# Macaron block on eight cores: transposes by DMA, an earlier LayerNorm, interleaved first tiles, and seven quadrant products for the FFN's V

## The edit

- The LayerNorm's scaling moves from VectorE to ScalarE, statistics are taken two tiles ahead in the FFN, and up to six buffers take the loads. From tile 2 on DMA transposes in SBUF put the normalised rows into one of two `xT` buffers; the copies from PSUM go. The attention's gain and bias move to VectorE.
- The first two FFN tiles are interleaved: K0, K1, R0, V0, R1, V1, with K0, R0 and V0 ordered by chunks of the contraction, and their weights loaded in pieces.
- From the third tile on, the FFN's V is made from seven products of quadrants (56 matmuls) instead of eight (64), with sums of operands on VectorE ahead and sums of results behind; some results are read from PSUM while they accumulate.
- The residual sum of the FFN moves to GpSimd. The later weights are first cast to bf16 in DRAM and then loaded by ScalarE's queue.
- In the attention the diagonal blocks of QK come first, and the denominator is computed behind the first block of AV.

```diff
+SEVEN_FFN_V = True
+SEVEN_ATT_V = False
+PLAIN_TILES = 2
 
 
 def is_attn(p):
     return p if p < NT else p - NT
+def seven(p):
+    if is_attn(p):
+        return SEVEN_ATT_V
+    return SEVEN_FFN_V and p >= PLAIN_TILES
...
+def stats_tiles(p):
+
+    if p == 15:
+        return (16, 17)
+    if p == 8:
+        return ()
+    n = p + 1 if is_attn(p) else p + 2
+    return (n,) if n < NPOS else ()
...
+    def again(self, t, key, before):
+        return self._use(t, key, self.at[before][0])
...
+    def pe_sum4(t, key, ps, lhs, slot, first, last):
+        for cc in range(4):
+            op = t.matmul(out=ps[:], lhsT=lhs(cc), rhs=w_7[:, slot, cc, :], start=(first and cc == 0),
+                          stop=(last and cc == 3), skip_group_check=True)
+        banks.done(op, key)
+
+    def pe_seven(t, p, act, sums):
+        def part(s, g):
+            return lambda cc: sums[:, s, cc, g * 128:(g + 1) * 128]
+
+        for g in range(2):
+            ps = banks.take(t, ("Vp", p, g))
+            pe_sum4(t, ("Vp", p, g), ps, part(0, g), 4, True, True)
+            ps = banks.take(t, ("Vq1", p, g))
+            pe_sum4(t, ("Vq1", p, g), ps, part(1, g), 0, True, False)
+            ps = banks.take(t, ("Vr1", p, g))
+            pe_sum4(t, ("Vr1", p, g), ps, part(2, g), 3, True, False)
+        for g in range(2):
+            ps = banks.again(t, ("Vq2", p, g), ("Vq1", p, g))
+            pe_sum4(t, ("Vq2", p, g), ps, lambda cc: act(4 + cc)[:, 256 + g * 128:384 + g * 128], 2, False, False)
+            ps = banks.again(t, ("Vr2", p, g), ("Vr1", p, g))
+            pe_sum4(t, ("Vr2", p, g), ps, lambda cc: act(cc)[:, g * 128:(g + 1) * 128], 1, False, False)
+        for g in range(2):
+            ps = banks.again(t, ("Vq3", p, g), ("Vq2", p, g))
+            pe_sum4(t, ("Vq3", p, g), ps, part(4, g), 6, False, True)
+            ps = banks.again(t, ("Vr3", p, g), ("Vr2", p, g))
+            pe_sum4(t, ("Vr3", p, g), ps, part(3, g), 5, False, True)
...
+    def pe_k_first(t):
+        for half in range(2):
+            ps = [banks.take(t, ("K", 0, 4 * half + j)) for j in range(4)]
+            for cc in range(8):
+                if half == 0:
+                    if cc % 2 == 0:
+                        t.wait_ge(d_fk[cc // 2], 16)
+                    t.wait_ge(v_mix, mix_no[0, "k", cc] + 1)
+                for j in range(4):
+                    jc = 4 * half + j
+                    op = t.matmul(out=ps[j][:], lhsT=w_a[:, cc, jc * 128:(jc + 1) * 128],
+                                  rhs=xkT(0)[:, cc, :], start=(cc == 0), stop=(cc == 7))
+                    if cc == 7:
+                        banks.done(op, ("K", 0, jc))
+            if half == 0:
+                for k in range(4):
+                    pe_transposes(t, 1, k)
...
+        pe_k_first(t)
+        pe_k(t, 1)
+        t.wait_ge(v_mix, mix_no[0, "r", 7] + 1)
+        pe_outer(t, "R", plain_r, lambda cc: xrT[:, cc, :], d_fr, 2)
+        t.wait_ge(act_ka, 8)
+        pe_outer(t, "V", quad, lambda cc: kaT(0)[:, cc, :], d_fv, 4)
+        pe_r(t, 1)
+        pe_v(t, 1)
...
+    def dma_transposes(sy, n):
+        xt_free(sy, n)
+        for b in range(4):
+            sy.wait_ge(s_norm, 4 * n + b + 1)
+            sy.dma_start_transpose(out=xTb[xt_no(n)][:, :, XO + b * 128:XO + (b + 1) * 128],
+                                   in_=xn[:, b, :]).then_inc(d_tr[xt_no(n)], 16)
...
+    def pool_y(g, p):
+        for i, b in enumerate(block_order(p)):
+            q = 4 * p + i
+            for h in range(2):
+                if (p, b, h) in summed_no:
+                    g.wait_ge(v_pr, summed_no[p, b, h])
+                else:
+                    banks.evacuated(g, prod_key(p, b, h))
+            g.wait_ge(d_xr[q % NXR], 16 * (q // NXR + 1))
+            y = xr[q % NXR][:].rearrange("p (s t) -> p s t", s=2)
+            g.tensor_tensor(out=y, in0=th[:, 2 * b:2 * b + 2, :], in1=y, op=ALU.add).then_inc(g_y, 1)
...
+    def pool_cast(g, name):
+        g.dma_start(out=WB[name], in_=W[name]).then_inc(d_cast[name], 16)
...
+    def act_weights(s, name, view):
+        s.wait_ge(d_cast[name], 16)
+        s.dma_start(out=view, in_=WB[name]).then_inc(d_w[name], 16)
...
+    def act_norm(s, n, b):
+        q = 4 * n + b
+        if b == 0 and n:
+            if n <= 2:
+                banks.wait(s, ("T", n - 1, 3))
+            else:
+                xt_there(s, n - 1)
+        s.wait_ge(g_nmr, q + 1)
+        e = q % 8
+        s.activation(out=xn[:, b, :], in_=xp[slot_of[q]], func=AF.Identity, scale=rstd[:, e:e + 1],
+                     bias=nmr[:, e:e + 1]).then_inc(s_norm, 1)
...
+    def act_esum(s, p, g):
+        if seven_before[p] is not None:
+            banks.evacuated(s, ("Vr3", seven_before[p], g))
+        ps = banks.wait(s, ("Vp", p, g))
+        op = s.copy(out=esum[:, g, :], in_=ps[:])
+        banks.release(op, ("Vp", p, g))
...
+        stats = [(m, b) for m in stats_tiles(p) for b in range(4)]
         for g in range(8):
-            if f % NT:
-                banks.evacuated(s, ("V", p - 1, g))
-            ps = banks.wait(s, ("R", p, g))
-            op = s.activation(out=th[:, g, :], in_=ps[:], func=AF.Tanh, scale=0.5)
-            banks.release(op, ("R", p, g))
-            if 1 <= g <= 4 and n < NPOS:
-                act_xt_evac(s, n, g - 1)
-            if 2 <= g <= 5 and mixes:
-                act_mix(s, n, 2 * (g - 2))
-                act_mix(s, n, 2 * (g - 2) + 1)
+            act_r_out(s, p, g)
+            if mixes and p >= 1 and g < 4:
+                act_mix(s, n, "k", 2 * g)
+                act_mix(s, n, "k", 2 * g + 1)
+            if g >= 4 and stats:
+                act_norm(s, *stats[g - 4])
+        if p == NT - 1:
+            act_weights(s, "w_k", RW[:, 8192:16384])
+            act_weights(s, "w_q", RW[:, 16384:24576])
         if mixes:
-            for i in range(8, 16):
-                act_mix(s, n, i)
+            act_mix(s, n, "r", 0)
+            act_mix(s, n, "r", 1)
+        if seven(p):
+            act_esum(s, p, 0)
+            act_esum(s, p, 1)
+        if mixes:
+            for i in range(2, 8):
+                act_mix(s, n, "r", i)
...
+    def v_act_sums(v, x, dst, sem, which=range(5)):
+        a11, a12 = x[:, 0:4, 0:256], x[:, 4:8, 0:256]
+        a21, a22 = x[:, 0:4, 256:512], x[:, 4:8, 256:512]
+        terms = ((a11, a22, ALU.add), (a21, a22, ALU.add), (a11, a12, ALU.add), (a21, a11, ALU.subtract),
+                 (a12, a22, ALU.subtract))
+        for i in which:
+            l, r, op = terms[i]
+            v.tensor_tensor(out=dst[:, i, :, :], in0=l, in1=r, op=op).then_inc(sem, 1)
+
+    def v_weight_sums(v):
+        b11, b12, b21, b22 = (w_7[:, i, :, :] for i in range(4))
+        v.tensor_tensor(out=w_7[:, 4, :, :], in0=b11, in1=b22, op=ALU.add).then_inc(v_ws, 1)
+        v.tensor_tensor(out=w_7[:, 5, :, :], in0=b11, in1=b12, op=ALU.add).then_inc(v_ws, 1)
+        v.tensor_tensor(out=w_7[:, 6, :, :], in0=b21, in1=b22, op=ALU.add).then_inc(v_ws, 1)
+        v.tensor_tensor(out=b12, in0=b12, in1=b22, op=ALU.subtract).then_inc(v_ws, 1)
+        v.tensor_tensor(out=b21, in0=b21, in1=b11, op=ALU.subtract).then_inc(v_ws, 1)
+
+    def v_gain(v, n):
+        xt_there(v, n)
+        x = xTb[xt_no(n)]
+        for cc in range(8):
+            v.tensor_scalar(out=x[:, cc, XO:XW], in0=x[:, cc, XO:XW], scalar1=gcol[:, cc:cc + 1],
+                            scalar2=bcol[:, cc:cc + 1], op0=ALU.mult, op1=ALU.add).then_inc(v_gb, 1)
+
+    def v_diff(v, p, g):
+        banks.evacuated(v, ("Vp", p, g))
+        e = esum[:, g, :]
+        ps = banks.wait(v, ("Vq1", p, g))
+        op = v.tensor_tensor(out=e, in0=e, in1=ps[:], op=ALU.subtract)
+        banks.release(op, ("Vq1", p, g))
+        banks.evacuated(v, ("Vq1", p, g))
+        ps = banks.wait(v, ("Vr1", p, g))
+        op = v.tensor_tensor(out=e, in0=e, in1=ps[:], op=ALU.subtract)
+        banks.release(op, ("Vr1", p, g))
...
+    def v_summed(v, p, key, g, b, h, last):
+        ps = banks.wait(v, key)
+        if not last:
+            banks.evacuated(v, ("Vr1", p, g))
+        op = v.tensor_tensor(out=tmp[:, last, :], in0=esum[:, g, :], in1=ps[:], op=ALU.add)
+        banks.release(op, key)
+        banks.evacuated(v, key)
+        v_prod(v, p, b, h, tmp[:, last, :]).then_inc(v_pr, 1)
...
+        for m in stats_tiles(p):
+            for b in range(4):
+                v_stats(v, m, b)
+        if p == 2 and seven(p):
+            v_weight_sums(v)
+        if n < NPOS and is_attn(n):
+            v_gain(v, n)
+        if mixes and p >= 1:
             v_carry_in(v, n)
             banks.wait(v, ("K", p, 7))
             for i in range(8):
-                v_mixing(v, n, i)
-            banks.wait(v, ("R", p, 7))
-        for g in range(8):
-            b, h = divmod(g, 2)
-            q = 4 * p + b
-            banks.evacuated(v, ("R", p, g))
-            ps = banks.wait(v, ("V", p, g))
```

(154 more changed lines are left out.)

548 lines of the change are left out of this document (349 added, 199 removed).

## The program it belongs to

```python
def ffn(x, W_r, W_k, W_v, mu_r, mu_k):
    x_prev = concatenate([zeros, x[:, :-1, :]], axis=1)
    xr = mu_r * x + (1.0 - mu_r) * x_prev
    xk = mu_k * x + (1.0 - mu_k) * x_prev
    r = sigmoid(xr @ W_r.T)
    k_act = square(relu(xk @ W_k.T))
    return r * (k_act @ W_v.T)

def attn(x):
    xn = layer_norm(x, ln_g, ln_b)
    q, k, v = split(xn @ qkv_w + qkv_b, 3)
    k = elu(k * sigmoid(xn @ gate_w + gate_b)) + 1
    q = elu(q) + 1
    a = (q @ k.T) * tril(ones)
    return (a @ v) / (sum(q * cumsum(k), -1) + 1e-6)

x = x + 0.5 * ffn(layernorm(x))
x = x + attn(layernorm(x))
x = x + 0.5 * ffn(layernorm(x))
```

## Baseline

| | before |
|---|---|
| median time, three runs | 1539.65 us (1536.71 to 1633.25) |
| the profiled execution | 1540.5 us span, slowest of 8 cores |
| spans of the cores | 1520.4 to 1540.5 us |
| TensorE matmul busy | 1428.0 us, 93% |
| VectorE busy | 840.8 us, 55% |
| ScalarE busy | 686.2 us, 45% |
| GpSimd busy | 125.7 us, 8% |
| mean granted TensorE clock | 0.975 and 0.977 of full speed on the two dies |

### Profiler output for the unedited kernel

How to read it: one execution, slowest core, us unless ns; L and a number is a source line. 1 busy time by engine, 2 the same in 40 slices (tenths; PEclk the granted TensorE clock), 3 DMA queues, 4 the chain that set the end, 5 groups by cost and what they waited for, 6 DMA issues and landing times.

```text
span 1540.5 us, 22609 instructions; the slowest of 8 cores (1520.4 to 1540.5 us)
## 1 busy us (share of the span) xinstructions
PE 1428.0 (93%) x7344; PEld 675.6 (44%) x7344; DVE 840.8 (55%) x1436; ACT 686.2 (45%) x1073; POOL 125.7 (8%) x212
## 2 busy tenths in 40 slices
PE   0799889988999999999999999999999899889998
PEld 0344434444444445454454445454444444444443
DVE  2566456655647564716327573715445576456762
ACT  1655545555534333324214232423346556564662
POOL 1100110011101010100001010100101110011000
PEclk9999999999999999999999999999999999999999
DMA  9844464445441313111130323111753443244322
GB/s 203 177 149 123 136 179 137 124 142 172 156 146 56 110 56 110 55 51 60 55 110 28 124 69 98 67 42 69 137 153 108 151 143 116 94 141 164 123 95 84
DMA packets 44178, 173.78 MB, mean 113 GB/s; under 512 B 5280, under 2 KB 5280, under 8 KB 42272
## 3 DMA queue, kind: packets, MB, share of 16 engines
q1 hardware_dynamic: 41904, 151.11, 29.3%
q0 software_dynamic: 2160, 21.23, 7.9%
HBM read 143.22 MB, written 50.33 MB: 126 GB/s over the span
## 4 chain that ended last, share of the span: by engine, by line
PE 66%; DMA 16%; DVE 8%; issue 7%; POOL 1%; ACT 1%; SPq 1%; DVEq 0%; POOLq 0%; ACTq 0%
PE ps L187 24%; PE ps L195 23%; PE ps L247 8%; PE ps L267 8%; DMA y1s<-xr 5%; DMA y<-xr 4%; DMA xp<-x 4%; DVE xr L541 4%; PE ps L180 3%; DMA xp<-y2s 2%; DVE bst L473 2%; DVE RC L512 1%; DVE xn L482 1%; DVE RB L532 1%; POOL vare L328 1%
## 5 line engine op out<-in xcount | busy, mean ns | idle before, releaser
L187 PE MATMUL ps<-xT,RA 128*128 128x512 bf16 x1536 | 336.2, 380 | 0.0
L512 DVE SCALAR_TENSOR_TENSOR RC<-xT,cols_s,RC 128x512 bf16<-128x512 bf16 x256 | 185.8, 748 | 141.2 <-ACT RC L388 140.9
L388 ACT ACTIVATE RC<-xT,cder 128x512 f32<-128x512 bf16 x256 | 177.6, 727 | 136.4 <-DVE RC L512 136.4
L187 PEld LDWEIGHTS ps<-xT,RA 128*128 128x128 bf16 x1536 | 149.7, 97 | 185.3
L473 DVE BATCH_NORM_STATS2 bst<-xp 128x6 f32<-128x512 f32 x192 | 122.6, 681 | 105.8 <-DMA xp<-x 59.4
L328 POOL TENSOR_SCALAR vare<-mv 128x1 f32<-128x1 f32 x96 | 44.3, 461 | 1319.4 <-DVE mv L475 1319.4
L180 PE MATMUL ps<-idb,xn 128*128 128x128 bf16 x768 | 63.2, 240 | 92.4 <-DVE xn L482 92.4
L426 ACT ACTIVATE RC<-ps,cder 128x512 f32<-128x512 f32 x64 | 44.0, 687 | 230.5 <-PE ps L187 230.5
L532 DVE SCALAR_TENSOR_TENSOR RB<-RC,ps 128x512 f32<-128x512 f32 x128 | 88.1, 689 | 86.3 <-PE ps L195 58.1
L195 PE MATMUL ps<-RB,RC 128*128 128x512 bf16 x512 | 130.2, 409 | 0.0
L195 PE MATMUL ps<-RA,RC 128*128 128x512 bf16 x512 | 124.5, 398 | 0.0
(11 more groups left out here) (55 smaller groups left out, 1332.0 us busy)
## 6 DMA issues: line engine op xcount, KB each, us to landing
xp<-x SPq DMA_DIRECT2D x32, 512.0 KB, 6.2
xr<-x SPq DMA_DIRECT2D x32, 512.0 KB, 4.1
y1s<-xr SPq DMA_DIRECT2D x32, 512.0 KB, 4.2
xp<-y1s SPq DMA_DIRECT2D x32, 512.0 KB, 3.6
xr<-y1s SPq DMA_DIRECT2D x32, 512.0 KB, 3.9
y2s<-xr SPq DMA_DIRECT2D x32, 512.0 KB, 4.1
xp<-y2s SPq DMA_DIRECT2D x32, 512.0 KB, 4.4
xr<-y2s SPq DMA_DIRECT2D x32, 512.0 KB, 3.7
```

The lines of the kernel that those rows point to most:

```text
L187: op = t.matmul(out=ps[:], lhsT=w[:, cc, jc * 128:(jc + 1) * 128], rhs=act[:, cc, :], start=(cc == 0), stop=(cc == 7))
L388: s.activation(out=u32[:, m % 2, :], in_=xT[:, cc, 0:TT], func=AF.Identity, scale=om[:, cc:cc + 1]).then_inc(act_u, 1)
L512: v.scalar_tensor_tensor(out=dst[:, cc, :], in0=xT[:, cc, 1:TT + 1], scalar=mu[:, cc:cc + 1], in1=u32[:, m % 2, :], op0=ALU.mult, op1=ALU. ...
```

## Forecast, written ahead of the run

TensorE, busy 93% of the span, was taken as the bound: gaps -61, slow matmuls -24, transposes -58, dropped matmuls -26, interleaving -10, together -179 to about 1361 us; stalls of about +20 led to 1378 us, between 1340 and 1432.

## On the chip

Change in run time: +2.3%.

The changed kernel took 1576.62 us (median of four runs, 1573.73 to 1588.91), the kernel before 1540.02 us in the same comparison: a ratio of 1.0227, 95% interval 1.0202 to 1.0251. It is slower. In some executions of every kernel here one die runs at a lower clock (1588.91 us in this one); the medians hold such executions, the ratios and their intervals leave them out. The profiled execution has a span of 1575.7 us on core 1, the slowest; the eight cores lie between 1524.3 and 1575.7 us, where those of before lay between 1520.4 and 1540.5 us.

A forecast was written before the change was run, and what follows sets the result against it.

The forecast's parts named there:

- gaps 61 us: FFN tiles: TensorE's waits of about 6 us per tile for normalised rows, fourth block loaded too late, would go: -61 us.
- slow matmuls 24 us: FFN, 14 tiles: eight matmuls at the lower clock after each gap, 1.7 us extra each time, would go: -24 us.
- transposes 58 us: TensorE: 704 of 768 transposes, 63.2 us for all, would leave it: -58 us.
- eight matmuls a tile 26 us: FFN, 14 tiles: seven products would drop eight matmuls, 1.89 us each time: -26 us.
- the way to the other side: FFN tiles: DMA transposes and GpSimd's residual sums slow VectorE and loads, each tile waits 10 us or more; near 1530 us.
- the forecast's own 40 us for an FFN tile: FFN: a tile would take about 40 us on TensorE, with VectorE nearly filling it at an estimated 35 to 38 us.
- the attention, which was to lose its transposes: Attention: it would lose only its transposes, part of the 58 us for all transposes leaving TensorE.
- The interleaved first tiles: Start of the first FFN: interleaving the first tiles would give perhaps 10 us more.
- The stops inside V: V product, 14 FFN tiles: waits for VectorE to take partial results, 1 to 2 us each, about +20 us.

## Review

### Why the prediction was wrong

The prediction was 1378 us, between 1340 and 1432; the kernel took 1576.6 us.

**The main cause.** The kernel is slower than before because its DMA transposes are issued beside other heavy DMA traffic, on the queue that also carries the stores and residual loads. On the slowest core four transposes took 85 us to issue at the end of the first FFN, and TensorE waited 69.2 us for K's weights, twice the 35 us that the span grew. Three interventions end it in different ways: with one cast of weights to bf16 instead of seven the wait is gone and the kernel took 1514.1 us (0.976 of the kernel before), with plain copies in the transposes' place 12 to 19 us of it are left (1527.1 us, 0.987), and with the stores moved ahead of the transposes, which then run behind the cast and the loads, 15 to 18 us (1533.7 us, 0.996). The first two compute wrong values; the third leaves nothing out. With the stores moved and three casts put later it took 1519.8 us, 0.985 of the kernel before. What no run separates is the overlap from the order in the queue: moving the stores changed both. The Trainium skill, "DMA: Bandwidth & Descriptors", section "Issuing engines are not separate DMA queues", says that transfers begun by ScalarE, the sync engine or GpSimd run on the same 16 DMA engines whoever starts them; this trace agrees: transposes of the sync queue, a cast of GpSimd's and two loads of ScalarE's, begun within 4 us, all took about 80 us.

**The step that failed first: the DMA side had no term.** The prediction counted what leaves TensorE (gaps 61 us, slow matmuls 24 us, transposes 58 us, eight matmuls a tile 26 us) and took the new transposes and casts for nothing, without a reason. It named their slowness only as the way to the other side, "10 us or more" in each FFN tile and 1530 us. The tiles did that only in part: tiles 2 to 7 take 45.3 us each after 50.2 before, and two of them, 49.7 and 49.1 us, pay for a late residual load. The largest loss sits in one wait, at the place where transposes, a cast, weight loads, stores and residual loads meet, and in the core that is hit worst: in the profiled execution the other seven cores ended 35 to 51 us earlier than the slowest, and in another a second core was within 5 us of it.

That wait explains why the kernel is slower, not the whole distance to the forecast. The seven other cores, at 1524 to 1540 us, are no faster than the kernel before (1520 to 1540 us), and the best repair is still 142 us over 1378. An estimate, from the stretches of both traces and the forecast's own 40 us for an FFN tile: of the 199 us between forecast and result 69 are this wait, 34 the first two tiles (10 us gained forecast, 24 lost), 32 the other six tiles of the first FFN, 31 the second FFN, and 21 the attention, which was to lose its transposes; 12 are left over. The gaps before the normalised rows were read as about 6 us in each tile; 61 us in 14 waits are 4.4 us each, and the sum used the 61.

**The interleaved first tiles: -10 us forecast, +24 us measured.** The trace shows where; no run undid it, so the reasons are read from the waits alone. Tile 2's K product starts at 171.4 us, 147.2 before. TensorE's starts in the first tiles, after the change:
```profile
59.20 9.88 PE L376 MATMUL ps<-RB,RW 128*128 128x512 bf16 x32 [13.36 <-ACT RC L681]
...
87.53 16.28 PE L399 MATMUL ps<-RW,RB 128*128 128x512 bf16 x64 [4.64 <-ACT RC L681]
110.03 15.28 PE L399 MATMUL ps<-RW,RB 128*128 128x512 bf16 x64 [6.22 <-ACT RC L698]
138.81 32.75 PE L321 MATMUL ps<-RW,RB 128*128 128x512 bf16 x128 [13.50 <-DVE RB L842]
171.40 13.98 PE L313 MATMUL ps<-RB,RW 128*128 128x512 bf16 x64
```
The first product now starts at 28.4 us instead of 44.4, but its second half wants PSUM banks that ScalarE reads only after it has normalised and copied tile 1 and done its share of mixing that tile's input for K. Another 10.5 us in four waits go to the pieces of the first weights. V of tile 0 goes by chunks of the contraction, so all its eight results come at the end together, and tile 1's mixing stands between them in VectorE's program: 13.5 us more.

**Gaps, slow matmuls and transposes in the FFN tiles: the mechanism was right, where nothing disturbs it.** With the waits for normalised rows, the matmuls at the low clock behind them (granted clock 0.51 over eight that took 3.62 us) and the transposes gone, an FFN tile should have come to about 40 us on TensorE. With one cast instead of seven the undisturbed tiles take 40.8 us, and so do three tiles of the second FFN in the changed kernel.

**Seven products: nearly even inside V, and a loss around it.** The stops inside V were forecast at 1 to 2 us a tile, so that V gains almost nothing; that held. An undisturbed V takes 13.2 us from its start to the next product, after 13.8 us for eight plain ones; its 56 matmuls alone would take 12.1 us at that pace, an estimate. What was not priced is that V now waits for five sums that VectorE makes after the mixing, and so for whatever makes the mixing late. That is 27.9 us in six waits. Two of 6.8 and 6.2 us follow residual loads that came late, and one of 9.8 us, in the second FFN's first tile, follows a load of rows that VectorE awaits for 7.3 us. The end is 8 us longer (14.7 us from the last matmul to the end of the kernel, 6.6 with plain products). With eight plain products alone, everything else as changed, the ratio to the kernel before was 0.990 (0.981 to 0.999) instead of 1.023. Read stretch by stretch, tiles 2 to 7 and the second FFN are 29 us shorter by it.

**The attention: 14 us of transposes went, and the span of it stayed.** Its tiles are 2 us shorter each, but the first one pays 7.1 us for VectorE and a low clock behind the 69 us hole (granted clock 0.58 over the hole; the 72 matmuls behind it take 17.3 us, 15.7 us where no hole stands before them), and the last one 6.2 us.

Left open: why one transpose blocks for 64 us on one core and for 19 us at most on another in the same execution, and why transposes of 0.50 MB filled 60% of the 16 DMA engines' time on the first.

### What to carry to other kernels

Work moved from a busy engine to DMA has a price in its queue as well as in its bytes: list what else is in flight at each place where it is issued, and what stands behind it in the same queue. Put stores and loads that an engine soon waits for ahead of anything that may be held up, and keep bulk casts and weight loads away from transposes. When a kernel runs on eight cores and the slowest counts, a stall of one core is the time.

### What the runs showed of the hardware

A DMA transpose of 256 KB within SBUF costs 1.2 us to issue and lands after 3.3 us (medians of the 88 of a core, most of them undisturbed); a plain copy of the same bytes costs 0.6 us and lands after 4.0 to 4.6 us. The Trainium skill, "Advanced Engine Details and Errata", section "X-Bar Transpose (TRN2)", says that transposing DMAs are as fast as regular ones; that holds here in the median (3.3 us against 4.0 us), and not beside a cast and weight loads, where four took 29 to 85 us to issue, four copies 6 to 37 us, and where the DMA engines of the worst core moved 75 GB/s.

An operation of VectorE with both inputs in SBUF slows down while GpSimd adds 128x1024 float32 values (2.34 us), as here, where it takes 2.46 us:
```profile
403.23 2.34 POOL L608 TENSOR_TENSOR xr<-RC,xr 128x1024 f32<-128x1024 f32 x1 [13.71 <-DVE RC L882]
...
403.66 2.46 DVE L882 SCALAR_TENSOR_TENSOR RC<-RC 128x512 f32<-128x512 f32 x1
```
The same product of 128x512 float32 values, with one input in PSUM and with both in SBUF (ns: least, median, most):
```profile
L882 DVE SCALAR_TENSOR_TENSOR RC<-RC,ps x72: 673/679/689, 123.9 to 1557.6; 128x512 f32<-128x512 f32 x72
L882 DVE SCALAR_TENSOR_TENSOR RC<-RC x56: 691/1376/2471, 214.1 to 1567.0; 128x512 f32<-128x512 f32 x56
```
The one that reads PSUM never takes more than 0.69 us, the other takes up to 2.47 us. The Trainium skill, "GPSIMD Engine Reference", lists in its specifications that GpSimd's SBUF interfaces are shared with VectorE, with contention for instructions with two SBUF inputs; the trace agrees.
